# Third block's feed-forward: every product as three float32r products of high and low parts

**Trace summary.** The page is one execution under the profiler, slowest core; times in us unless marked ns, Lnnn a source line. Parts: engine busy times, 40 slices in busy tenths (PEclk is TensorE's granted clock), DMA queues, the critical chain, the costliest instruction groups (busy, mean ns, idle before and its releaser), DMA issues. The chain is left out here.

```text
span 1665.9 us, 28327 instructions
## 1 busy us (share of the span) xinstructions
PE 1436.3 (86%) x9255; PEld 1138.6 (68%) x9255; DVE 984.1 (59%) x2396; ACT 795.3 (48%) x1921; POOL 604.8 (36%) x817
## 2 busy tenths in 40 slices
PE   6689999599999999969699997884877659999995
PEld 4578888577777777635477675463544559999984
DVE  4858888855555555559666655445676624434342
ACT  3634444365555555448565654432757324333331
POOL 0319999454334343330264442000102522222222
PEclk9779999899999999979799999897888669999998
DMA  8000213239400000010000001005103721111110
GB/s 282 26 7 26 78 38 120 92 95 288 111 2 1 1 2 1 1 38 1 17 1 1 2 1 54 22 1 213 45 1 102 277 85 51 51 52 48 54 46 7
DMA packets 67390, 97.49 MB, mean 59 GB/s; under 512 B 7840, under 2 KB 56880, under 8 KB 66224
## 3 DMA queue, kind: packets, MB, share of 16 engines
q1 hardware_dynamic: 61968, 82.94, 16.1%
q0 software_dynamic: 5280, 12.74, 2.3%
HBM read 61.86 MB, written 35.63 MB: 59 GB/s over the span
## 5 line engine op out<-in xcount | busy, mean ns | idle before, releaser
L1417 POOL TENSOR_SCALAR XT<-XT,l1x_rs 128x256 f32<-128x256 f32 x256 | 117.9, 481 | 191.7 <-DVE l1x_rs L1301 191.7
L1305 DVE TENSOR_REDUCE l1x_nmax<-bank 128x2 f32<-128x512 f32 x128 | 87.4, 684 | 110.3 <-PE bank L1127 110.3
L1244 ACT ACTIVATE XT<-bank,l1x_nmax 128x256 f32<-128x256 f32 x256 | 119.0, 472 | 68.6 <-DVE l1x_nmax L1305 68.5
L2582 PEld LDWEIGHTS bank<-XT,l3x_qw 128*128 128x128 f32 x1248 | 147.9, 195 | 3.5 <-issue 0.9
L2594 PE MATMUL bank<-l3x_wd,CT 128*128 x624 | 144.3, 385 | 6.1 <-issue 5.9
L2582 PE MATMUL bank<-XT,l3x_qw 128*128 128x128 f32 x1248 | 148.4, 277 | 1.0 <-issue 0.5
L2594 PEld LDWEIGHTS bank<-l3x_wd,CT 128*128 128x128 f32 x624 | 116.5, 192 | 24.5 <-issue 9.7
L1139 PE MATMUL bank<-ident,XT 128*128 128x128 f32 x768 | 120.7, 280 | 7.5 <-DVE l2x_pt L1312 3.5
L851 DVE SCALAR_TENSOR_TENSOR X<-bank,l0f_gates,X 128x256 f32<-128x256 f32 x288 | 118.8, 473 | 1.3 <-PE bank L775 1.3
L1139 PEld LDWEIGHTS bank<-ident,XT 128*128 128x128 f32 x768 | 84.6, 140 | 41.3 <-issue 20.6
L806 ACT ACTIVATE l0f_h<-bank 128x512 f32<-128x512 f32 x72 | 43.2, 599 | 133.9 <-PE bank L759 133.8
(11 more groups left out here) (530 smaller groups left out, 3847.9 us busy)
## 6 DMA issues: line engine op xcount, KB each, us to landing
slots<-blank SPq DMA_DIRECT2D x9, 1987.5 KB, 22.3
l3x_wu<-in_L_ffn_W SPq DMA_DIRECT2D x8, 1024.0 KB, 18.6
l3x_wd<-in_L_ffn_W SPq DMA_DIRECT2D x8, 1024.0 KB, 8.5
XT<-slots SPq DMA_DIRECT2D x39, 132.5 KB, 2.1
l0f_wu<-in_L_ffn_upT SPq DMA_DIRECT2D x18, 128.0 KB, 2.2
l0f_wd<-in_L_ffn_downT SPq DMA_DIRECT2D x18, 128.0 KB, 2.4
X<-in_x SPq DMA_DIRECT2D x4, 512.0 KB, 5.4
l0x_later<-in_L_xattn_W_f1T SPq DMA_DIRECT2D x1, 2048.0 KB, 12.0
```

The lines of the kernel that those rows point to most:

```text
L1244: act.activation(pr[n % 3][:, i, q, :], sc[(2 * n + i) % 3][:, q * S:(q + 1) * S], ACT.Exp, bias=nmax[:, n % 3, i, q:q + 1], accum_out=sum ...
L1305: dve.tensor_reduce(nmax[:, n % 3, i, :], sc[(2 * n + i) % 3][:].rearrange("p (q s) -> p q s", q=QT), AX, ALU.max, negate=True).then_inc(m ...
L1417: pool.tensor_scalar(t, t, rs[:, n % 3, i, q:q + 1], 1.0, ALU.mult, ALU.mult).then_inc(norm_ok, 1)
L2582: last = pe.matmul(up_b[i % 2][half][:, j * P:(j + 1) * P], chosen[i % 2][:, k, m * P:(m + 1) * P], xT[i % 2][:, k, :], start=k == 0, stop ...
```

**Starting point.**

| what | value |
|---|---|
| device time, median of 3 | 1677.77 us |
| span of the profiled execution | 1665.9 us (its own device time is not listed apart) |
| mean granted TensorE clock over the span | 0.929 |
| PE / DVE / ACT / POOL busy, share of the span | 86% / 59% / 48% / 36% |
| `l2_ffn`: first Wv product starts | 1046.45 us |
| `l2_ffn`: last of the 328-column products ends, hidden values turned next | 1088.76 us |
| `l2_ffn`: first output product starts, last one ends | 1092.52 us, 1135.53 us |
| granted clock, 1104 to 1112 us | 0.64 and 0.51 (two stretches of 4 us) |

**Computes.**

```python
def _L2_ffn_ref(x, Wv, bv, Wg, bg, Wp, alpha, g_r, b_r, g_c, b_c, W1, b1, W2, b2):
    E, INNER, P, K = (8, 32, 8, 2)
    V = jnp.einsum('bsh,dh->bsd', x, Wv) + bv
    Vf = V.reshape(-1, DV)
    r = Vf @ Wg.T + bg
    pv = jnp.einsum('epd,nd->nep', Wp, Vf)
    c = jnp.sqrt(jnp.sum(pv * pv, axis=-1)) / np.sqrt(P)
    s = _ln(r, g_r, b_r) + jax.nn.sigmoid(alpha) * _ln(c, g_c, b_c)
    topv, sel = jax.lax.top_k(s, K)
    w = jax.nn.softmax(topv, axis=-1)
    delta = jnp.zeros_like(Vf)
    for e in range(E):
        h = jax.nn.silu(Vf @ W1[e].T + b1[e])
        out = h @ W2[e].T + b2[e]
        we = jnp.sum(jnp.where(sel == e, w, 0.0), axis=-1)
        delta = delta + out * we[:, None]
    return (Vf + delta).reshape(V.shape)
# x = x + _L2_ffn_ref(_layernorm(x), ...)
```

**Change tried.** Every product of this stage takes its two operands as a high part (rounded to float32r) and a low part (the rest), and is the sum of three float32r products: high by high, low by high, high by low. GpSimd makes the parts of the weights, the identity in float32r, the normalised rows of chunks 2 and 3, and does the weighing. ScalarE writes the high parts of activations where it wrote float32 before, and VectorE the low ones. The Wv products run a chunk ahead of the 328-column ones.

```diff
 # tensor engine
+                def thirds(w, hi, lo):
+                    return [(w[part], x, k) for part, x in ((0, hi), (1, hi), (0, lo)) for k in range(KD)]
 def turn_rows(c):
-                    pe.wait_ge(xn_ready, TPC * (c + 1))
+                    pe.wait_ge(xn_ready, TPC * (c + 1))        # c < 2
+                        pe.wait_ge(xn_late, TPC * (c - 1))     # c >= 2
 def first_products(c):
-                        for k in range(KD):
-                            last = pe.matmul(bank[m][:], wv[:, k, m * P:(m + 1) * P], XT[:, k, c * CH:(c + 1) * CH], start=k == 0, stop=k == KD - 1)
+                        for i, (w, x, k) in enumerate(thirds(wv_r, xh, xl)):
+                            last = pe.matmul(bank[m][:], w[:, k, m * P:(m + 1) * P], x[:, c % 2, k, :], start=i == 0, stop=i == 3 * KD - 1)
+                def second_products(c):
-                        for k in range(KD):
-                            last = pe.matmul(bank[2 + t % 2][:, 0:N1], vT[:, c, k, j * P:(j + 1) * P], w1[:, k, :], start=k == 0, stop=k == KD - 1)
+                        for i, (w, x, k) in enumerate(thirds(w1_r, *vT)):
+                            last = pe.matmul(bank[2 + t % 2][:, 0:N1], x[:, c, k, j * P:(j + 1) * P], w[:, k, :], start=i == 0, stop=i == 3 * KD - 1)
 def outputs(c, half):
                     pe.wait_ge(t_ok, 3 * (c + 1))
+                    pe.wait_ge(t_lo, 3 * (c + 1))
-                        pe.matmul(y, weT[:, c % 2, w], b2[:], start=True, stop=False)
-                        for k in range(2):
-                            pe.matmul(y, hT[:, c % 2, k, w], w2[:, k, :], start=False, stop=False)
+                        for i, (part, x) in enumerate(((0, weT[0]), (1, weT[0]), (0, weT[1]))):
+                            pe.matmul(y, x[:, c % 2, w], b2_r[part][:], start=i == 0, stop=False)
+                        for part, x, k in thirds(w2_r, *hT):
+                            pe.matmul(y, x[:, c % 2, k, w], part[:, k, :], start=False, stop=False)
                         for k in range(KD):
-                            last = pe.matmul(y[:, k * P:(k + 1) * P], vT[:, c, k, w], K.ident[:], start=False, stop=k == KD - 1)
+                            for x in vT:
+                                last = pe.matmul(y[:, k * P:(k + 1) * P], x[:, c, k, w], ident_r[:], start=False, stop=k == KD - 1 and x is vT[1])
                 turn_rows(0)
                 turn_rows(1)
-                pe.wait_ge(loaded, LOADED)
+                pe.wait_ge(w_ok, 1)
                 first_products(0)
                 turn_rows(2)
                 first_products(1)
+                pe.wait_ge(w_ok, 2)
+                second_products(0)
                 turn_rows(3)
                 first_products(2)
+                second_products(1)
                 first_products(3)
+                second_products(2)
+                second_products(3)
+                pe.wait_ge(w_ok, 5)
                 turn_hidden(0)
 # scalar engine: the copies write xh, vT[0], weT[0], hT[0]; copy_v(2), copy_v(3) move ahead of the sigmoid and root_css(0)
 # gpsimd
+                def split(w, parts):
+                    for k in range(KD):
+                        pool.tensor_scalar(parts[0][:, k, :], w[:, k, :], 1.0, None, ALU.mult).then_inc(w_hi, 1)
+                def rest(w, parts, n):
+                    pool.wait_ge(w_hi, n)
+                    for k in range(KD):
+                        last = pool.tensor_tensor(parts[1][:, k, :], w[:, k, :], parts[0][:, k, :].bitcast(F32), ALU.subtract)
+                    last.then_inc(w_ok, 1)
+                pool.wait_ge(norm.coef_ok, 2)
+                pool.wait_ge(loaded, LOADED)
+                split(wv, wv_r)
+                split(w1, w1_r)
+                rest(wv, wv_r, 2)
+                rest(w1, w1_r, 4)
+                normalise(2)
+                normalise(3)
+                split(w2, w2_r)
...
+                rest(w2, w2_r, 6)
...
+                weigh(0)
+                weigh(1)
 # vector engine
+                def low_x(c):
...
+                        dve.tensor_tensor(xl[:, c % 2, k, :], bank[4 + c % 2 * KD + k][:], xh[:, c % 2, k, :].bitcast(F32), ALU.subtract).then_inc(x_lo, 1)
+                def low_v(c):
...
+                        dve.scalar_tensor_tensor(vT[1][:, c, m, :], bank[m][:], bv[:, m:m + 1], vT[0][:, c, m, :].bitcast(F32),
+                                                 ALU.add, ALU.subtract).then_inc(v_lo, 1)
+                def low_turned(c):
...
+                        dve.tensor_tensor(hT[1][:, c % 2, k, :], bank[6 + k][:], hT[0][:, c % 2, k, :].bitcast(F32), ALU.subtract).then_inc(t_lo, 1)
                 normalise(0)
                 normalise(1)
-                normalise(2)
+                low_x(0)
+                low_x(1)
                 dve.wait_ge(loaded, LOADED)
+                low_v(0)
+                low_x(2)
+                low_v(1)
                 add_bias(0)
-                normalise(3)
+                low_x(3)
+                low_v(2)
                 add_bias(1)
+                low_v(3)
                 choose(0)
                 add_bias(2)
                 weigh(0)
                 add_bias(3)
                 choose(1)
+                low_turned(0)
                 weigh(1)
+                low_turned(1)
                 for c in range(NC):
                     add_outputs(c)
+                    if c + 2 < NC:
+                        low_turned(c + 2)
```

More of the change, by code:

```diff
@@ L1710, in l2_ffn @@
         bv, b1, b2 = sb("bv", [P, KD]), sb("b1", [P, N1]), sb("b2", [E, D])
+        wv_r, w1_r, w2_r = ([sb(n + part, [P, KD, cols], F32R) for part in ("hi", "lo")] for n, cols in (("wv", D), ("w1", N1), ("w2", D)))
+        b2_r, ident_r = [sb("b2" + part, [E, D], F32R) for part in ("hi", "lo")], sb("ident_r", [P, P], F32R)
+        xh, xl = (sb(n, [P, 2, KD, CH], F32R) for n in ("xh", "xl"))
         gb, alpha = sb("gb", [P, 2, 2, E]), sb("alpha", [P, 1])
-        xn, vT, r = sb("xn", [P, 2, TPC, D]), sb("vT", [P, NC, KD, CH]), sb("r", [P, NT, N1])
+        xn, r = sb("xn", [P, 2, TPC, D]), sb("r", [P, NT, N1])
+        vT = [sb("vT" + part, [P, NC, KD, CH], F32R) for part in ("hi", "lo")]
         pv2, css = sb("pv2", [P, TH, E * PROJ]), sb("css", [P, TH * E])
@@ L1716, in l2_ffn @@
         mask, ex, sm, we = sb("mask", [P, TH, E]), sb("ex", [P, TH, E]), sb("sm", [P, TH, 1]), sb("we", [P, NT, E])
-        hid, hT, weT = sb("hid", [P, NT, NH]), sb("hT", [P, 2, 2, CH]), sb("weT", [E, 2, CH])
+        hid = sb("hid", [P, NT, NH])
+        hT = [sb("hT" + part, [P, 2, 2, CH], F32R) for part in ("hi", "lo")]
+        weT = [sb("weT" + part, [E, 2, CH], F32R) for part in ("hi", "lo")]
         norm = Normaliser(K, "l2f_ln", ctx)
@@ L1724, in l2_ffn @@
             K.sem("l2f_" + n) for n in names)
+        we_ok, xn_late = K.sem("l2f_weok"), K.sem("l2f_xnlate")
+        w_hi, w_ok, x_lo, v_lo, t_lo = (K.sem("l2f_" + n) for n in ("whi", "wok", "xlo", "vlo", "tlo"))
         LOADED = 16 * 8
@@ L1740, in _ @@
             def _(pe):
+                def thirds(w, hi, lo):
+                    return [(w[part], x, k) for part, x in ((0, hi), (1, hi), (0, lo)) for k in range(KD)]
                 def turn_rows(c):
-                    pe.wait_ge(xn_ready, TPC * (c + 1))
+                    if c < 2:
+                        pe.wait_ge(xn_ready, TPC * (c + 1))
+                    else:
+                        pe.wait_ge(xn_late, TPC * (c - 1))
                     if c >= 2:
                         pe.wait_ge(t_read, KD * (c - 1))
+                        pe.wait_ge(x_lo, KD * (c - 1))
                     for k in range(KD):
@@ L1751, in first_products @@
                     pe.wait_ge(t_read, KD * (c + 1))
+                    pe.wait_ge(x_lo, KD * (c + 1))
                     if c:
                         pe.wait_ge(v_ok, KD * c)
+                        pe.wait_ge(v_lo, KD * c)
                     for m in range(KD):
-                        for k in range(KD):
-                            last = pe.matmul(bank[m][:], wv[:, k, m * P:(m + 1) * P], XT[:, k, c * CH:(c + 1) * CH], start=k == 0, stop=k == KD - 1)
+                        for i, (w, x, k) in enumerate(thirds(wv_r, xh, xl)):
+                            last = pe.matmul(bank[m][:], w[:, k, m * P:(m + 1) * P], x[:, c % 2, k, :], start=i == 0, stop=i == 3 * KD - 1)
                         last.then_inc(v_done, 1)
+                def second_products(c):
                     pe.wait_ge(v_ok, KD * (c + 1))
+                    pe.wait_ge(v_lo, KD * (c + 1))
                     for j in range(TPC):
@@ L1769, in turn_hidden @@
                     pe.wait_ge(v_ok, KD * NC)
+                    pe.wait_ge(v_lo, KD * NC)
                     pe.wait_ge(t_read, KD * NC)
+                    pe.wait_ge(x_lo, KD * NC)
                     if c:
                         pe.wait_ge(t_ok, 3 * c)
+                        pe.wait_ge(t_lo, 3 * c)
                     for j in range(TPC):
```

(58 more changed lines are left out.)

**After the run.** Slower: a run takes 0.78% more time than it did.

The changed kernel takes 1687.95 us (median of 12 executions, 1679.90 to 1701.03) against 1672.95 us for the kernel before (12 executions beside it, 1671.44 to 1678.26). The ratio is 1.0078, 95% interval 1.0055 to 1.0101: slower by about 13 us (the two medians alone differ by 15.0). The forecast was 1674 us, between 1664 and 1683.

The account below looks back on a forecast made before the run. TensorE, nearly always busy in the stage's second half, was taken as the bound: outputs ending near 1130 against 1135.5 us gave 5.5 us, less 2 for the clock, about 3.5 us. It predicted 1674 us, between 1664 and 1683.

Parts of the forecast that it names:

- I give back 2 us for a lower clock after the longer pauses: Whole stage: 2 us of the 5.5 us gain given back for a lower TensorE clock, leaving about 3.5 us.
- A tile of outputs at 1.56 us, 9 us saved in 16 tiles: Output products: a tile takes about 1.56 us instead of 2.13, so sixteen tiles save about 9 us.
- From the first output product to the last, 28 us of products and 1 or 2 of waits: Outputs on TensorE: from about 1100.8 us, this work ends near 1130 us, against 1135.5 before.
- The dip of the kernel before, put at 2.5 us: Outputs: a clock dip between 1104 and 1112 us cost some 2.5 us and may not come back.
- First product 3 us later: Stage start: GpSimd first makes the weights' parts, so the first product starts some 3 us later.
- 328-column products end near 1088.7, as before: Third chunk: these products queue behind `choose` on VectorE, which now starts later, yet end near 1088.7 us, as before.
- Weighing on GpSimd 4.7 us: Weighing moved to GpSimd: about 4.7 us against 2.3 on VectorE, turning the hidden values 2 us later.
- The low parts stand behind `choose(1)`, first output near 1100.8: First turned chunk's low parts wait on VectorE, moving the first output product from 1092.5 to about 1100.8 us.
- The other side, 128-column float32r products at 0.21 us: Output identity products: strongest opposing case, 0.21 us each rather than 0.12, adding 6 us, time 1680 us.

**Why the prediction was wrong.**

The main cause of the outcome is TensorE's clock after the pauses that the change puts into its stream: 4.6 us before the first Wv product, where the kernel before had none, 8.8 us within the 328-column products of the third chunk, where the kernel before had 3.6 us ahead of them, and 8.2 us before the first output product instead of 2.5. The granted clock fell to 0.50 in each, and behind the last it stayed there for 24 us. Products into an unread bank, run in the three pauses and nothing else changed, took the kernel from 1.0078 of the time before to 1.0002 and the stage from 106.3 to 91.8 us. In the last pause alone they took 10.6 us off the stage, though the first output product waited exactly as long as without them. A pause by itself need not cost this: 5 us of wait put in front of the outputs of the kernel before left its time at 1.0001. So the clock is shown as the cause, and what kept it down for 24 us isn't.

- **The failed step: "I give back 2 us for a lower clock after the longer pauses."** The half clock cost about 15 us (14.5 by the stage with the pauses filled). It made the first Wv products 2.4 us longer (5.3 us instead of 2.9), the 328-column products between 1086.3 and 1091 some 2.2, and in the outputs six tiles of 3.26 us instead of 1.85 (8.5 us) and two turns of a hidden chunk 2.1. Two of the three pauses lie where the forecast had them, and the late first product is the third; their effect on the speed of what follows was taken as a margin, though the profile before showed a dip to 0.51 behind a wait of only 1.64 us. The Trainium skill (TensorE: Matmul & The Clock Gate, Part 1: The HAM clock gate) says that "the default state is throttled, and activity releases the throttle". The trace agrees on the fall, to 0.50 in each of the three pauses. On the release it differs: twice it shows 24 us at 0.50 with TensorE's records back to back, so activity as the profile counts it didn't release the clock for that long, and here the measurement decides.
- **A tile of outputs at 1.56 us, 9 us saved in 16 tiles.** At full clock it takes 1.85 us, so 0.28 less than the 2.13 of float32, and 16 tiles save 4.5 us, half of the forecast. Within a series of equal products the step is the 0.11 to 0.12 us that the forecast used, 128 columns included; where the kind of operand changes, from the identity to b2 and from b2 to W2, it is 0.20 to 0.22.
- **From the first output product to the last, 28 us of products and 1 or 2 of waits.** It was 44.0 us. Of the 14.5 us more, 10.6 are the clock and 4.5 the size of a tile. Smaller errors nearly cancel: sixteen tiles of 1.56 us and three turns of 1.4 us (1096.69 to 1098.09 before) are 29.2 us and not 28, and the added waits didn't come. The dip of the kernel before, put at 2.5 us, is 3.2 by the starts of its tiles.
- **First product 3 us later.** It was 4.6 us (1051.02 against 1046.45). The three steps of GpSimd that it waits for took 5.0 us; the high parts cost 0.84 us for 256 columns into float32r, where the rows of that operation with float32 output before had 0.48 to 0.55.
- **328-column products end near 1088.7, as before.** They ended at 1094.1. The wait behind `choose(0)` was there as forecast, 8.78 us; the 5 us more are the later start and the half clock on both sides of it.
- **Weighing on GpSimd 4.7 us.** 3.65 us, against 2.3 on VectorE. It ended at 1095.16 and the turn of the gates began at 1095.26, so the 1.2 us of idle time before the turn end with it; the 8.22 us before the outputs don't.
- **The low parts stand behind `choose(1)`, first output near 1100.8.** Right in mechanism: the wait of 8.22 us before the first output product ends with them, at 1104.95, and the 4 us come from the late end of the 328-column products. Putting them inside `choose(1)` took the kernel to 1.0010.
- **The other side, 128-column float32r products at 0.21 us.** They cost 0.11 us at full clock. The time went to that side, but not by this way.

With its own stage at full clock the change is worth what was measured with the pauses filled, nothing: what the cheaper products save, the late start, the wait behind `choose(0)` and the later outputs take. That comparison favours it, as the kernel before has two dips of its own in this stage:

```profile
1072.00:1076.00 4.00, 2.52 (x6) 1.69 (x7) 3.42 (x33) 2.65 (x4) 0.00 (x0) 0.80 0.00 0
1076.00:1080.00 4.00, 4.00 (x12) 2.40 (x11) 2.00 (x7) 3.37 (x3) 0.00 (x0) 0.77 0.00 0
...
1104.00:1108.00 4.00, 3.94 (x12) 2.71 (x12) 1.90 (x6) 0.00 (x0) 0.00 (x0) 0.64 0.00 0
1108.00:1112.00 4.00, 4.00 (x15) 3.07 (x15) 0.75 (x2) 0.00 (x0) 0.00 (x0) 0.51 0.00 0
```

In the first, 16 passes of 328 columns took 6.2 us from start to start where they take 4.5 otherwise, and the second took 3.2 us. An estimate from these is that up to 5 us could be had in the kernel before too; no run filled its pauses.

Open: why the half clock lasted 24 us with float32r outputs after a pause of 8.22 us, some 10 us with float32 outputs after the same pause, about 7 us with float32r after 3.69 us, and 4 to 5 us when a pause of 7.38 us was put into the kernel before. With float32 outputs the changed kernel took 1.0047 of the time before, less than its 1.0078, which fits a kind of product that holds the clock down once it has fallen; but with the pauses filled the same float32r products ran at 1.00 throughout, and one profile of each variant doesn't settle it. Open too is why the filled pauses and the early low parts together measured 1.0029, more than either alone: their profile is 4.3 us longer than that of the filled pauses, all of it in the last block.

**What to carry to other kernels.**

Price a wait that you put into TensorE's stream by what follows it, not by its length: at half clock a tile of outputs took 3.26 us instead of 1.85, and over the outputs that was 10.6 us, where the cheaper products saved 4.5. When work moves to a queue that already holds a long chain (here ten microseconds of expert choice on VectorE), look at what the first consumer behind it waits for and put that piece into the chain's own waits. To learn whether a loss is waiting or clock, fill the pause with products that nobody reads: if the time falls while the waits stay, and the granted clock stays at 1.00, it is the clock. Fill the pauses of the kernel that you compare with too, if it has dips of its own.

**What the runs showed of the hardware.**

- Products in three float32r parts aren't much cheaper than float32 when they are short: a tile of outputs took 1.85 us against 2.13, with 13 products instead of 10 passes. For 328 columns six products took 0.90 us against 1.10 for four passes (both from start to start of a tile at full clock).
- TensorE stayed at half clock for 24 us with its records back to back, in two of two profiles of the changed kernel, and returned after 4 to 10 us in variants of it and of the kernel before.
- A filler of 7 us in a pause of 8.2 us kept the clock at 1.00 over the 1.35 us that remained.
- A pause can be free: 5 us of added wait in front of the outputs of the kernel before left the time at 1.0001, since a later wait and a dip of the clock went away.
- The last block's scatters took 40.9, 44.3 and 49.5 us in three profiles of the same kernel, so one pair of profiles can differ by 9 us in a stage that no edit touched.
